# A cross-attention and two-expert feed-forward kernel on one core: GpSimd centres four tiles, bias tables filled by DMA, the last unit in plain fp32, engine orders written anew

## The chip, the core and the metric

The kernel runs on one core of a Trainium2 chip. A core has a matrix engine (TensorE, PE in the profile; PEld is its weight load), a vector engine (VectorE, DVE), a scalar engine (ScalarE, ACT), GpSimd (POOL) and a sync engine (SP) that only issues transfers. Each works through its own list of instructions in order; semaphores tie the lists together. The metric is the time of one execution on the device in microseconds; lower is better.

## What is computed

Tokens are x (32 x 64 x 256, so 2048 rows of 256). Each is first layer-normed and attends to the 64 memory rows of its batch entry; then it is layer-normed again and goes through one of two experts, chosen by a gate. Everything is float32.

```
x = x + attention(layernorm(x), ctx, mask)     # softmax(q k^T / 16) k, 64 keys, masked
y = layernorm(x)
s = y @ Wg.T                                    # two gate scores per token
h0 = gelu(y @ W0a.T + b0a);  out0 = h0 @ W0b.T + b0b   # 256 -> 512 -> 256
h1 = relu(y @ W1a.T + b1a);  out1 = h1 @ W1b.T + b1b
x = x + (out0 if argmax(s) == 0 else out1)
```

## The kernel before

**Attention** goes over 16 tiles of 128 tokens, in six groups `ATT` (tiles 0-1, 2-3, 4-5, 6-7, 8-11, 12-15). Per tile: DVE takes mean and variance (`first_stats`), ACT writes mean - x (`centre`), PE turns it (`turn_xc`), ACT copies it out of PSUM (`keep_xc_t`), PE makes the scores, DVE takes the maximum, ACT the exponentials, PE turns the probabilities and makes the readout, DVE adds it to x (`add_readout`), and the second mean, the squares and the gate value follow. GpSimd makes 1/sqrt(variance) (`first_scale`, `second_scale`).

**Sorting.** For each group, `flag`, `rank` and `set_place` work out where each token goes in an order sorted by expert: those of expert 0 from the front, those of expert 1 from the back. GpSimd scatters the rows by an indirect transfer (`scatter(t)`) into `routed` in HBM, and SP loads them back in slots of 256 tokens (`reload(s)`), as soon as enough groups are scattered: reload(3) needs the scatter of tile 11, reload(5) that of tile 15.

**Feed-forward** goes over eight slots and nine units. Slot 7 may be mixed, so its second tile is run by unit 8 with the other expert. Per slot, `second_norm` writes the normed rows (DVE for slots 0 and 1, GpSimd for the rest), PE turns them (`turn_x2n`), ACT and DVE split them into a rounded part and a rest (`keep_x2t`, `x2t_low`). Matmuls are run on fp32r operands, rounded float32, three products in place of one: high x high, low weights x high, high x low. Per unit there are two halves q of the hidden width: `first_product(u, q)` (12 matmuls), Gelu on ACT (`bend`), `merge` on DVE, `keep_hi` and `hidden_low` to split the hidden rows, `second_product(u, q)` (12 matmuls). Weights of the unit's expert are copied within SBUF from `wi_all` to one of three buffers `wi_sel` by SP (`choose_weights(u)`: 512 KB for each q, and a bias row between the two); `merge` takes a maximum of both activation branches with a bias table `act_bias`, in which the branch not chosen has a large negative bias. `add_base` and, for slot 7, `take_first` and `take_second` add the rows, and GpSimd stores them by an indirect transfer (`send(s, t)`).

**Orders.** Nothing schedules at run time: each engine's order is the list of calls at the end of its function, planned ahead. PE also runs matmuls on zeros (`keep_warm`) where it would wait. Around the change: `load_biases` (L310, L311) and `biases` (L609 to L612) fill `act_bias` through a small load, a matmul on ones (`spread_b_out`, L1105) and copies; `centre` is L529, `second_norm` on GpSimd L448, `scatter` L439, `send` L454, `reload` L339 and L335, the weight copies L353, `turn_x2n` L1165, the first products L1185 to L1191, the second L1214 to L1222, `take_first` L893 and L896, `take_second` L903.

## Time and profile before

| | us |
|---|---|
| median of 3 runs (lowest, highest) | 100.79 (100.45, 101.75) |
| the profiled execution | 101.35 |
| its span, first to last instruction | 99.6 |
| PE busy | 85.7 |
| DVE busy | 73.6 |
| ACT busy | 68.7 |
| GpSimd busy | 56.5 |

The sums below are made against the profiled execution, which is one run; its time lies 0.56 us over the median. Busy time of an engine counts only where that engine is waited for, so the stretches of the span are read one by one. A line such as L439 is a line of the kernel; a tile's name is that of the buffer, which can be shared: the normed rows x2n lie in `wi`, the output rows in `wo`, the Gelu branch in `xc`, and the last unit's hidden rows in `x2t_hi` and `x2t_lo`.

### The profile page before, as it was taken

What the parts mean: (1) busy time and instruction counts of PE and PEld (TensorE: products, weight loads), DVE (VectorE), ACT (ScalarE), POOL (GpSimd) and SP (SyncE); (2) the same over time, 40 slices, a digit from 0 to 9 for tenths busy, and PEclk for the clock granted to TensorE, in tenths of its full rate; (3) what the DMA queues carried; (4) which work ended last, traced back from release to release, by engine and by line L of the source; (5) the groups of instructions that cost most, each with busy time, mean ns of one, the idle gap of its engine ahead of it and who ended that gap; (6) DMA issues with size and microseconds to landing.
All of it is one profiled execution on the core that took longest, in us unless ns stands there. A gap on an engine that the chain in (4) does not pass through costs nothing.

```text
span 99.6 us, 2744 instructions
## 1 busy us (share of the span) xinstructions
PE 85.7 (86%) x867; PEld 76.5 (77%) x867; DVE 73.6 (74%) x236; ACT 68.7 (69%) x186; POOL 56.5 (57%) x79
## 2 busy tenths in 40 slices
PE   3999877898778895599999999999999999999900
PEld 3976546637547785379998999999999999999800
DVE  5365986999999899987878759559596687573710
ACT  2377899989999999925976855657857466635200
POOL 3970615388838879775047788158976061733150
PEclk9999999999999999958999999999999999999995
DMA  0999999999598229879449995599999961112011
GB/s 29 323 299 329 436 380 413 397 379 381 216 381 274 67 66 366 314 185 399 172 111 328 423 393 184 165 322 359 383 406 366 376 266 64 53 59 105 0 53 53
DMA packets 12593, 25.58 MB, mean 257 GB/s; under 512 B 1698, under 2 KB 6946, under 8 KB 12324
## 3 DMA queue, kind: packets, MB, share of 16 engines
q1 hardware_dynamic: 10994, 21.18, 58.7%
q0 software_dynamic: 1536, 4.23, 11.8%
q8 instruction: 7, 0.11, 0.5%
q14 instruction: 6, 0.05, 0.1%
q10 hardware_dynamic: 50, 0.00, 0.0%
HBM read 10.53 MB, written 4.23 MB: 148 GB/s over the span
## 4 chain that ended last, share of the span: by engine, by line
PE 49%; ACT 17%; DMA 9%; DVE 9%; SPq 7%; issue 4%; POOLq 1%; POOL 1%; ACTq 0%
DMA x_sb<-x 9%; PE ps_hid L1185 8%; PE ps_hid L1187 7%; PE ps_hid L1191 7%; PE ps_y L1214 7%; PE ps_y L1216 7%; PE ps_y L1222 7%; ACT probs L545 4%; ACT square L558 3%; PE ps_turn L1165 3%; ACT xc L587 3%; DVE wi_all L832 2%; DVE stats L762 2%; SPq L307 2%; SPq L301 2%
## 5 line engine op out<-in xcount | busy, mean ns | idle before, releaser
L454 POOL DMA_INDIRECT out<-wo,slot_rows x16 | 15.5, 971 | 14.2 <-DVE wo L878 7.9
L860 DVE SCALAR_TENSOR_TENSOR ps_hid<-ps_hid,bias_sel,xc 128x256 f32<-128x256 f32 (+1 forms) x36 | 15.2, 472 | 7.0 <-ACT xc L587 6.8
L439 POOL DMA_INDIRECT routed<-rows,place x16 | 17.2, 1073 | 5.7 <-issue 4.0
L587 ACT ACTIVATE xc<-ps_hid,bias_sel 128x256 f32<-128x256 f32 (+1 forms) x36 | 14.5, 459 | 7.9 <-PE ps_hid L1191 7.9
L1185 PE MATMUL ps_hid<-x2t_hi,wi_sel 128*128 128x256 f32 (+1 forms) x72 | 19.0, 296 | 0.0
L1187 PE MATMUL ps_hid<-x2t_hi,wi_sel 128*128 128x256 f32 (+1 forms) x72 | 18.3, 287 | 0.0
L1214 PE MATMUL ps_y<-wo_all,hid_hi 128*128 x64 | 16.0, 283 | 0.0
L1216 PE MATMUL ps_y<-wo_all,hid_hi 128*128 x64 | 15.7, 280 | 0.0
L1185 PEld LDWEIGHTS ps_hid<-x2t_hi,wi_sel 128*128 128x128 f32 x72 | 14.1, 196 | 0.7 <-issue 0.7
L1187 PEld LDWEIGHTS ps_hid<-x2t_hi,wi_sel 128*128 128x128 f32 x72 | 14.1, 196 | 0.0
L871 DVE TENSOR_TENSOR hid_lo<-ps_hid,hid_hi 128x512 fp32r<-128x512 f32 x16 | 11.0, 689 | 4.2 <-ACT hid_hi L596 4.0
L596 ACT CAST hid_hi<-ps_hid 128x512 fp32r<-128x512 f32 x16 | 9.4, 585 | 6.9 <-DVE ps_hid L860 6.7
L1077 PE MATMUL ps_y<-zeros 128*128 128x128 bf16 x135 | 11.1, 238 | 1.7 <-POOL ident L460 1.7
L1214 PEld LDWEIGHTS ps_y<-wo_all,hid_hi 128*128 128x128 f32 x64 | 12.1, 190 | 0.0
L1216 PEld LDWEIGHTS ps_y<-wo_all,hid_hi 128*128 128x128 f32 x64 | 12.1, 189 | 0.0
L1191 PE MATMUL ps_hid<-x2t_lo,wi_sel 128*128 128x256 f32 (+1 forms) x72 | 11.8, 287 | 0.0
L1077 PEld LDWEIGHTS ps_y<-zeros 128*128 128x128 bf16 x135 | 10.0, 109 | 2.1 <-DVE zeros L916 1.6
L1222 PE MATMUL ps_y<-wo_all,hid_lo 128*128 x64 | 10.1, 280 | 0.0
L1191 PEld LDWEIGHTS ps_hid<-x2t_lo,wi_sel 128*128 128x128 f32 x72 | 10.1, 196 | 0.0
L448 POOL TENSOR_SCALAR wi<-slot_rows 128x256 f32<-128x256 f32 x12 | 6.5, 550 | 5.3 <-DMA slot_rows<-routed 5.2
L529 ACT ACTIVATE xc<-x_sb,mean_var 128x256 f32<-128x256 f32 x16 | 7.8, 508 | 1.9 <-DVE mean_var L764 1.8
L762 DVE BATCH_NORM_STATS2 stats<-x_sb 128x6 f32<-128x256 f32 x16 | 6.6, 411 | 3.2 <-DMA x_sb<-x 3.2
(98 smaller groups left out, 176.4 us busy)
## 6 DMA issues: line engine op xcount, KB each, us to landing
wi_sel<-wi_all SPq DMA_DIRECT2D x18, 512.0 KB, 4.5
x_sb<-x SPq DMA_DIRECT2D x8, 256.0 KB, 7.3
ctx_t_sb<-ctx_t SPq DMA_DIRECT2D x8, 256.0 KB, 7.3
ctx_sb<-ctx SPq DMA_DIRECT2D x8, 256.0 KB, 8.6
slot_rows<-routed SPq DMA_DIRECT2D x7, 260.0 KB, 2.8
...
```

The source lines that it names most:

```text
L439: pool.indirect_dma_start(routed, bass.IndirectOffsetOnAxis(ap=place[:, t:t + 1], axis=0), rows[:, t], None).then_inc(scattered[A.a], 16)
L454: pool.indirect_dma_start(out, bass.IndirectOffsetOnAxis(ap=ids, axis=0), out_sb[:, s % 2, t], None).then_inc(stored[s % 2], 16)
L587: last = act.activation(curve[:, q, c, toks_of(u)], hid_ps(u, q)[:, c], ACT.Gelu, bias=bias_sel[:, u % WI_BUFS, 2 * q + c:2 * q + c + 1])
L860: last = dve.scalar_tensor_tensor(out=hid_ps(u, q)[:, c], in0=hid_ps(u, q)[:, c], scalar=bias_sel[:, u % WI_BUFS, k:k + 1], in1=curve[:, q ...
L871: dve.tensor_tensor(hid_of(u, q, 1), hid_ps(u, q), hid_of(u, q, 0).bitcast(F32), ALU.subtract).then_inc(hid_lo_done, 1)
L1077: pe.matmul(ps_y[0][:, 0:P], zeros[:, :], zeros[:, :], start=True, stop=True)
L1185: pe.matmul(dst(c), weight(0, k, c), hi, start=(c == 0 and k == 0), stop=False, skip_group_check=True)
L1187: pe.matmul(dst(c), weight(1, k, c), hi, start=False, stop=False, skip_group_check=True)
L1191: last = pe.matmul(dst(c), weight(0, k, c), x2t_lo[:, s % 2, k, toks_of(u)], start=False, stop=(k == KC - 1), skip_group_check=True)
L1214: pe.matmul(y_of(u, t), hid_of(u, q, 0)[:, c, toks], weight(0, c), start=False, stop=False, skip_group_check=True)
L1216: pe.matmul(y_of(u, t), hid_of(u, q, 0)[:, c, toks], weight(1, c), start=False, stop=False, skip_group_check=True)
L1222: last = pe.matmul(y_of(u, t), hid_of(u, q, 1)[:, c, toks], weight(0, c), start=False, stop=(q == 1 and c == 1), skip_group_check=True)
```

## The change

- `centre` of tiles 4 to 7 goes from ACT to GpSimd, in front of `first_scale` for groups 1 and 2.
- The bias table is filled by three transfers from HBM; b_out is broadcast to 128 rows. The copies on ACT and the matmul on PE go.
- The last unit's weights (`wi_last`, `wo_last`) are loaded from HBM as they are, its rows (`x2t_last`) and hidden rows (`hid_last`) stay unsplit in float32, and its products are plain fp32 matmuls: 4 per first product and 2 per second, in place of 12 and 6. Its keep_hi and hidden_low go.
- The orders of all five engines are new in places.

```diff
@@ -57,6 +57,9 @@
     return next(A for A in ATT if A.end * P >= min(TOK, (s + 2) * GROUP))
 
 
+POOL_TILES = (4, 5, 6, 7)
+
+
 def xattn_ffn(nc, x, ctx, ctx_t, mask, gate_w, w_in, b_in, w_out, b_out, out):
...
         side = sb("side", [P, TILES])
         chosen = sb("chosen", [P, 2])
 
...
+        wi_last = ctx_t_sb[:, 2:4]
         part = wo[:, 2 * TILES:2 * TILES + 1]
...
@@ -307,8 +310,11 @@
                 sp.dma_start(ctx_sb[:, g], ctx[g]).then_inc(ctx_loaded[g], 16)
 
             def load_biases():
-                sp.dma_start(b_in_sb[:, :], b_in).then_inc(b_in_loaded, 16)
-                sp.dma_start(b_out_row[:, :, :], b_out).then_inc(b_out_loaded, 16)
+
+                sp.wait_ge(bias_zero, 2)
+                sp.dma_start(act_bias[:, 0, 0:EC], b_in[:, 0:EC]).then_inc(biases_loaded, 16)
+                sp.dma_start(act_bias[:, 1, EC:2 * EC], b_in[:, EC:2 * EC]).then_inc(biases_loaded, 16)
+                sp.dma_start(act_bias[:, :, 2 * EC:], b_out.broadcast_to((P, E, D))).then_inc(biases_loaded, 16)
 
             def load_wi():
                 sp.dma_start(wi[:, :, :], w_in).then_inc(wi_loaded, 16)
@@ -342,19 +348,30 @@
             def choose_weights(u):
                 if u < WI_BUFS:
                     sp.wait_ge(wi_lo_done, E)
-                    sp.wait_ge(bias_ready, 3)
+                    sp.wait_ge(biases_loaded, 48)
                 else:
                     sp.wait_ge(first_done, 2 * (u - WI_BUFS + 1))
                     sp.wait_ge(curve_done, 2 * (u - WI_BUFS + 1))
                     sp.wait_ge(hid_done, 2 * (u - WI_BUFS + 1))
                     sp.wait_ge(y_set, u - WI_BUFS + 1)
                 b = u % WI_BUFS
+                if u == UNITS - 1:
+                    sp.wait_ge(scores_done, len(ATT))
                 for q in range(2):
-                    sp.dma_start(wi_sel[:, b:b + 1, q].bitcast(F32), wi_all[:, bass.ds(expert_of[u], 1), q].bitcast(F32)
-                                 ).then_inc(wi_chosen[b][q], 16)
+                    if u == UNITS - 1:
+                        sp.dma_start(wi_last[:, q].unsqueeze(1),
+                                     w_in.rearrange("p k (e q f) -> p e q k f", e=E, q=2)[:, bass.ds(expert_of[u], 1), q]
+                                     ).then_inc(wi_last_loaded[q], 16)
+                    else:
+                        sp.dma_start(wi_sel[:, b:b + 1, q].bitcast(F32),
+                                     wi_all[:, bass.ds(expert_of[u], 1), q].bitcast(F32)).then_inc(wi_chosen[b][q], 16)
                     if q == 0:
                         sp.dma_start(bias_sel[:, b:b + 1], act_bias[:, bass.ds(expert_of[u], 1)]
                                      ).then_inc(bias_chosen[b], 16)
+                if u == UNITS - 1:
+                    sp.dma_start(wo_last[:, :, :].unsqueeze(1),
+                                 w_out.rearrange("p (e c) d -> p e c d", e=E)[:, bass.ds(expert_of[u], 1)]
+                                 ).then_inc(wo_last_loaded, 16)
 
             load_x(0)
@@ -400,12 +417,12 @@
             choose_weights(4)
             choose(5)
             reload(5)
+            choose_weights(5)
             choose(6)
             reload(6)
-            choose_weights(5)
+            choose_weights(6)
             choose(7)
             reload(7)
-            choose_weights(6)
             choose_weights(7)
             choose_weights(8)
@@ -447,6 +464,13 @@
                 for t in range(TILES):
                     pool.tensor_scalar(x2n[:, s % 2, t], rows_of(s)[:, t, 0:D], rows_of(s)[:, t, NM2:NM2 + 1],
                                        rows_of(s)[:, t, RS2:RS2 + 1], ALU.add, ALU.mult).then_inc(x2n_done, 1)
+
+            def centre(t):
+                pool.wait_ge(aggr_done, t + 1)
+                if t >= 4:
+                    pool.wait_ge(xc_turned, (t - 4) // 2 + 1)
+                pool.tensor_scalar(xc[:, t % 4], x_sb[:, t], mean_var[:, t, 0:1], -1.0, ALU.subtract, ALU.mult
+                                   ).then_inc(xc_pool_done, 1)
 
             def send(s, t):
@@ -470,7 +494,11 @@
             pool.affine_select(out=before_me[:, :], in_=ones_bf[:, :], compare_op=ALU.is_gt, fill=0.0, base=0,
                                pattern=[[1, P]], channel_multiplier=-1).then_inc(before_ready, 1)
             first_scale(ATT[0])
+            centre(4)
+            centre(5)
             first_scale(ATT[1])
+            centre(6)
+            centre(7)
             first_scale(ATT[2])
             first_scale(ATT[3])
...
@@ -574,6 +602,12 @@
                     act.wait_ge(first_done, 2 * (s - 1))
                 act.copy(x2t_hi[:, s % 2], ps_turn[:, :]).then_inc(x2t_hi_done, 1)
 
+            def keep_last():
+
+                act.wait_ge(x2_turned, SLOTS)
+                act.copy(x2t_last[:, :, :], ps_turn[:, :].rearrange("p (k n) -> p k n", k=KC)[:, :, P:]
+                         ).then_inc(x2t_last_done, 1)
+
             def bend(u, q):
@@ -591,9 +625,9 @@
             def keep_hi(u, q):
                 n = 2 * u + q
                 act.wait_ge(hid_done, n + 1)
-                if 0 < u < UNITS - 1:
+                if u:
                     act.wait_ge(second_done, n - 1)
-                act.copy(hid_of(u, q, 0), hid_ps(u, q)).then_inc(hid_hi_done, 1)
+                act.copy(hid_of(q, 0), hid_ps(u, q)).then_inc(hid_hi_done, 1)
 
@@ -602,15 +636,6 @@
             def wo_hi(e):
                 act.wait_ge(wo_loaded, 16)
                 act.copy(wo_all[:, e, 0], wo[:, e * EC:(e + 1) * EC]).then_inc(wo_hi_done[e], 1)
-
-            def biases():
-                act.wait_ge(b_in_loaded, 16)
-                act.wait_ge(bias_zero, 2)
-                act.copy(act_bias[:, 0, 0:EC], b_in_sb[:, 0:EC]).then_inc(bias_ready, 1)
-                act.copy(act_bias[:, 1, EC:2 * EC], b_in_sb[:, EC:2 * EC]).then_inc(bias_ready, 1)
-                act.wait_ge(b_out_spread, 1)
-                act.copy(act_bias[:, :, 2 * EC:], ps_hid[0][:, :].rearrange("p (e d) -> p e d", e=E)
-                         ).then_inc(bias_ready, 1)
 
             def set_y(u):
@@ -636,10 +661,6 @@
             exps(1)
             keep_xc_t(1)
             keep_probs_t(ATT[0])
-            centre(4)
-            centre(5)
-            centre(6)
-            centre(7)
             exps(2)
             exps(3)
             keep_xc_t(2)
...
@@ -857,7 +876,8 @@
                 dve.wait_ge(curve_done, n + 1)
                 for c in range(2):
                     k = EC + 2 * q + c
-                    last = dve.scalar_tensor_tensor(out=hid_ps(u, q)[:, c], in0=hid_ps(u, q)[:, c],
+                    dst = hid_last[:, q, c] if u == UNITS - 1 else hid_ps(u, q)[:, c]
+                    last = dve.scalar_tensor_tensor(out=dst, in0=hid_ps(u, q)[:, c],
                                                     scalar=bias_sel[:, u % WI_BUFS, k:k + 1],
                                                     in1=curve[:, q, c, toks_of(u)],
                                                     op0=ALU.add, op1=ALU.max)
@@ -866,9 +886,9 @@
             def hidden_low(u, q):
                 n = 2 * u + q
                 dve.wait_ge(hid_hi_done, n + 1)
-                if 0 < u < UNITS - 1:
+                if u:
                     dve.wait_ge(second_done, n - 1)
-                dve.tensor_tensor(hid_of(u, q, 1), hid_ps(u, q), hid_of(u, q, 0).bitcast(F32), ALU.subtract
+                dve.tensor_tensor(hid_of(q, 1), hid_ps(u, q), hid_of(q, 0).bitcast(F32), ALU.subtract
                                   ).then_inc(hid_lo_done, 1)
 
...
@@ -1088,7 +1106,10 @@
 
             def turn_xc(p):
                 for t in (2 * p, 2 * p + 1):
-                    pe.wait_ge(xc_done, t + 1)
+                    if t in POOL_TILES:
+                        pe.wait_ge(xc_pool_done, POOL_TILES.index(t) + 1)
+                    else:
+                        pe.wait_ge(xc_done, t + 1 - sum(p < t for p in POOL_TILES))
                     for k in range(KC):
                         last = pe.transpose(ps_turn[:, (t % 2) * D + k * P:(t % 2) * D + (k + 1) * P],
@@ -1099,11 +1120,6 @@
                 pe.wait_ge(gate_row_done, 1)
                 pe.matmul(gate_diff, ones_f[:, :], gate_row[:, :], start=True, stop=True)
                 open_y(1, 2).then_inc(gate_spread, 1)
-
-            def spread_b_out():
-                pe.wait_ge(b_out_loaded, 16)
-                pe.matmul(ps_hid[0][:, :], ones_f[:, :], b_out_row[:, :, :].rearrange("o e d -> o (e d)"),
-                          start=True, stop=True).then_inc(b_out_spread, 1)
 
             def scores(A):
@@ -1168,9 +1184,20 @@
 
             def first_product(u, q):
                 n, s = 2 * u + q, min(u, SLOTS - 1)
-                pe.wait_ge(wi_chosen[u % WI_BUFS][q], 16 * (u // WI_BUFS + 1))
+                if u < UNITS - 1:
+                    pe.wait_ge(wi_chosen[u % WI_BUFS][q], 16 * (u // WI_BUFS + 1))
                 if u:
                     pe.wait_ge(hid_lo_done, n - 1)
+                if u == UNITS - 1:
+                    pe.wait_ge(wi_last_loaded[q], 16)
+                    pe.wait_ge(x2t_last_done, 1)
+                    for c in range(2):
+                        for k in range(KC):
+                            w = wi_last[:, q, k, c * P:(c + 1) * P]
+                            last = pe.matmul(hid_ps(u, q)[:, c], w, x2t_last[:, k], start=(c == 0 and k == 0),
+                                             stop=(k == KC - 1), skip_group_check=True)
+                    last.then_inc(first_done, 1)
+                    return
                 pe.wait_ge(x2t_hi_done, s + 1)
 
@@ -1207,19 +1234,27 @@
                     pe.wait_ge(wo_lo_done, E)
                 if q == 0:
                     pe.wait_ge(y_set, u + 1)
+                if u == UNITS - 1:
+                    pe.wait_ge(wo_last_loaded, 16)
+                    pe.wait_ge(hid_done, n + 1)
+                    for c in range(2):
+                        last = pe.matmul(y_of(u, 1), hid_last[:, q, c], wo_last[:, 2 * q + c, :], start=False,
+                                         stop=(q == 1 and c == 1), skip_group_check=True)
+                    last.then_inc(second_done, 1)
+                    return
                 pe.wait_ge(hid_hi_done, n + 1)
                 for c in range(2):
...
                     for t in tiles_of(u):
                         toks = slice((t - tiles_of(u)[0]) * P, (t - tiles_of(u)[0] + 1) * P)
-                        last = pe.matmul(y_of(u, t), hid_of(u, q, 1)[:, c, toks], weight(0, c), start=False,
+                        last = pe.matmul(y_of(u, t), hid_of(q, 1)[:, c, toks], weight(0, c), start=False,
                                          stop=(q == 1 and c == 1), skip_group_check=True)
                 last.then_inc(second_done, 1)
...
...
             pe.wait_ge(total_done, 5)
             turn_x2n(1)
+            turn_probs(ATT[5])
+            first_product(0, 1)
             readout(ATT[5])
+            keep_warm(12)
+            end_warm()
             first_product(1, 0)
             second_product(0, 0)
```

The lists of calls of ACT, DVE and PE differ in many more places, among them: on ACT add_up(4) stands ahead of bend(0,0), and a weight cast ahead of squares 6 and 7 has moved behind them; on DVE gate(2) stands ahead of first_stats(8), and set_place(4) and second_norm(1) ahead of the casts' rests; on PE rank(4) stands ahead of first_product(0,0), and turn_x2n(7) ahead of first_product(5,1).

SP's queue behind reload(5), before. The reload of slot 5 is the first row, that of slot 6 the fourth; `slot_rows<-routed 128x2x260` is a reload, 128x260 one half of reload(7), `wi_sel<-wi_all` one half of a weight copy:

```order
L339 DMA slot_rows<-routed 128x2x260
L339 ISA
L339 REGISTER_ALU
L339 DMA slot_rows<-routed 128x2x260
L353 ISA
L353 DMA wi_sel<-wi_all 128x1024
L356 ISA
L356 DMA bias_sel<-act_bias 128x264
L353 ISA
L353 DMA wi_sel<-wi_all 128x1024
L335 ISA x2
L335 DMA slot_rows<-routed 128x260
```

SP's queue from the same place, now:

```order
L345 DMA slot_rows<-routed 128x2x260
L366 ISA
L366 DMA wi_sel<-wi_all 128x1024
L369 ISA
L369 DMA bias_sel<-act_bias 128x264
L366 ISA
L366 DMA wi_sel<-wi_all 128x1024
L345 ISA
L345 REGISTER_ALU
L345 DMA slot_rows<-routed 128x2x260
L366 ISA
L366 DMA wi_sel<-wi_all 128x1024
```

Unit 5's copies (the first wi_sel pair) stood behind reload(6); they now stand ahead of it, and unit 6's, which begin in the last row, ahead of reload(7). Before, reload(7) followed unit 5's copies.

GpSimd from second_scale of group 4 (tiles 8 to 11), before. `routed<-rows` is a scatter, `wi<-slot_rows` a second_norm of one slot's two tiles:

```order
L427 TENSOR_SCALAR var_eps<-x_square 128x4
L430 TENSOR_TENSOR rows<-var_eps,minus_half 128x4
L439 DMA routed<-rows,place 2048x260 x4
L448 TENSOR_SCALAR wi<-slot_rows 128x256 x2
L427 TENSOR_SCALAR var_eps<-x_square 128x4
L430 TENSOR_TENSOR rows<-var_eps,minus_half 128x4
```

The same place now:

```order
L444 TENSOR_SCALAR var_eps<-x_square 128x4
L447 TENSOR_TENSOR rows<-var_eps,minus_half 128x4
L456 DMA routed<-rows,place 2048x260 x3
L465 TENSOR_SCALAR wi<-slot_rows 128x256 x2
L456 DMA routed<-rows,place 2048x260
L444 TENSOR_SCALAR var_eps<-x_square 128x4
L447 TENSOR_TENSOR rows<-var_eps,minus_half 128x4
```

second_norm(2), two tiles, has moved in between scatter(10) and scatter(11).

PE at its end, before: the last four matmuls of second_product(7, 1), then second_product(8, 0), behind which second_product(8, 1) repeats its rows.

```order
L1222 MATMUL ps_y<-wo_all,hid_lo 128x256 x4
L1214 ISA
L1214 MATMUL ps_y<-wo_all,x2t_hi 128x256
L1216 ISA
L1216 MATMUL ps_y<-wo_all,x2t_hi 128x256
L1214 ISA
L1214 MATMUL ps_y<-wo_all,x2t_hi 128x256
L1216 ISA
L1216 MATMUL ps_y<-wo_all,x2t_hi 128x256
L1222 MATMUL ps_y<-wo_all,x2t_lo 128x256 x2
```

PE at its end, now:

```order
L1249 MATMUL ps_y<-wo_all,hid_hi 128x256
L1251 ISA
L1251 MATMUL ps_y<-wo_all,hid_hi 128x256
L1249 MATMUL ps_y<-wo_all,hid_hi 128x256
L1251 MATMUL ps_y<-wo_all,hid_hi 128x256
L1257 MATMUL ps_y<-wo_all,hid_lo 128x256 x4
L1241 MATMUL ps_y<-ctx_t_sb,hid_last 128x256 x4
```

Twelve fp32r matmuls on x2t_hi and x2t_lo have become four on hid_last.

## Rows read from the trace of the kernel before

**Rows 1.** slices of the span: busy tenths in 40 equal slices, PE and DVE

```profile
PE   3999877898778895599999999999999999999900
DVE  5365986999999899987878759559596687573710
```

**Rows 2.** windows: length; busy PE, PEld, DVE, ACT, POOL; clock; DMA share; GB/s

```profile
38.90:40.60 1.70, 0.00 (x0) 0.00 (x0) 1.67 (x6) 1.70 (x5) 1.41 (x2) 1.00 0.99 387
...
43.00:45.80 2.80, 2.80 (x14) 2.80 (x15) 2.60 (x12) 0.03 (x1) 2.31 (x4) 0.52 0.96 305
...
62.00:64.00 2.00, 2.00 (x20) 2.00 (x19) 1.26 (x3) 1.49 (x4) 0.55 (x1) 1.00 0.52 142
```

**Rows 3.** the chain that ended last, its end: start us, us, what

```profile
93.02 0.48 DVE wo L893
...
94.11 0.96 POOL out L454
...
95.35 1.19 POOLq L64
```

**Rows 4.** timeline of PE and DVE, the tail: start us, us, engine line

```profile
88.67 0.22 PE L1185 MATMUL ps_hid<-x2t_hi,wi_sel 128*128 128x128 f32 x1
...
91.29 0.33 PE L1214 MATMUL ps_y<-wo_all,hid_hi 128*128 x1
...
92.28 0.63 PE L1222 MATMUL ps_y<-wo_all,hid_lo 128*128 x4
...
94.83 0.48 DVE L903 SCALAR_TENSOR_TENSOR wo<-ps_y,chosen,wo 128x256 f32<-128x256 f32 x1 [0.66 <-PE ps_y L1222]
```

**Rows 5.** groups by form: count, busy us, mean ns; the last unit's copies

```profile
L596 ACT CAST x2t_hi<-ps_hid 128x256 fp32r<-128x256 f32 x2 | 0.7, 372 | 1.4 <-DVE ps_hid L860 1.4
```

**Rows 6.** timeline of PE: the spread of b_out

```profile
20.26 1.12 PE L1105 MATMUL ps_hid<-b_out_row,ones_f 1*128 1x512 f32 x2
```

**Rows 7.** groups by form: centring, its nearest form on GpSimd, the bias copy

```profile
L529 ACT ACTIVATE xc<-x_sb,mean_var 128x256 f32<-128x256 f32 x16 | 7.8, 508 | 1.9 <-DVE mean_var L764 1.8
...
L448 POOL TENSOR_SCALAR wi<-slot_rows 128x256 f32<-128x256 f32 x12 | 6.5, 550 | 5.3 <-DMA slot_rows<-routed 5.2
...
L612 ACT COPY act_bias<-ps_hid 128x512 f32<-128x512 f32 x1 | 0.6, 599 | 0.0
```

**Rows 8.** timeline of DVE: the shift of tiles 2 and 3, x group 4

```profile
11.68 0.16 DVE L774 TENSOR_TENSOR shift<-minus_max,rstd 128x2 f32<-128x2 f32 x1
...
16.91 0.43 DVE L762 BATCH_NORM_STATS2 stats<-x_sb 128x6 f32<-128x256 f32 x1 [0.74 <-DMA x_sb<-x]
```

**Rows 9.** windows, columns as above: between two landings of x

```profile
16.90:23.90 7.00, 5.81 (x70) 3.71 (x72) 6.78 (x26) 6.64 (x23) 5.02 (x5) 1.00 1.04 390
```

**Rows 10.** timeline of GpSimd, SP and PE: scatter(11), reload(3) and (4), second_norm(3), turn_x2n(3)

```profile
44.01 0.96 POOL L439 DMA_INDIRECT routed<-rows,place  x1 [0.30 <-issue]
...
50.00 1.35 SPq L339 DMA_DIRECT2D slot_rows<-routed  x2
...
52.83 1.09 POOL L448 TENSOR_SCALAR wi<-slot_rows 128x256 f32<-128x256 f32 x2 [1.65 <-DMA slot_rows<-routed]
...
53.53 0.88 PE L1165 MATMUL ps_turn<-ident,wi 128*128 128x128 f32 x4
```

**Rows 11.** timeline of SP, and of PE at turn_x2n(7)

```profile
62.45 1.37 SPq L339 DMA_DIRECT2D slot_rows<-routed  x2
64.09 0.51 SPq L353 DMA_DIRECT2D wi_sel<-wi_all  x1
...
65.38 0.73 SPq L353 DMA_DIRECT2D wi_sel<-wi_all  x1
66.94 1.24 SPq L335 DMA_DIRECT2D slot_rows<-routed  x2
...
74.12 0.60 PE L1165 MATMUL ps_turn<-ident,wi 128*128 128x128 f32 x4
```

**Rows 12.** weight copies wi_sel: issue to landing

```profile
DMA to landing us min/median/max: 3.5/4.5/5.1
```

204 lines of the change are left out of this document (98 added, 106 removed).

## The prediction

> **What bounds the kernel now.** I read the page first, for where each engine is full [rows 1]. PE's slices run at 9 without a gap from the eighteenth slice to the thirty-eighth, that is from about 42 us of the 99.6 to about 94; DVE reads 9 in the middle slices just ahead and only 5 to 8 behind them. So there are three stretches: one of loading and attention up to about 43 us, one where PE is full, and a tail. The windows say it sharper [rows 2]: from 38.90 to 40.60 PE does nothing while DVE is busy 1.67 and ACT 1.70 of 1.70 us; from 43.00 to 45.80 PE is busy throughout but its granted clock is 0.52, the lower of its two levels (1.2 against 2.4 GHz), after that idle time; from 62 to 64 PE is busy 2.00 of 2.00 at full clock, as in every window up to 90. In the last part the chain of waits [rows 3] leaves PE: take_first at 93.02, then GpSimd issues the last two stores at 94.11 and 95.35. A microsecond saved counts in the first stretch only if PE's full stretch starts earlier and never has to wait later on; in the full stretch only if PE's own work shrinks; in the tail directly.
>
> **The tail: the last unit in plain fp32.** Before, its two first products are 24 matmuls; they and the 12 of second(7,1) follow one another, 88.67 to 91.29 for the first 24, and the last four of second(7,1) are issued from 92.28 [rows 4]. Its hidden rows go through a copy on ACT, 0.372 us, and then a subtraction on DVE, twice [rows 5]. Now there are 8 fp32 matmuls of 128 columns and 4 of 256. What does such a matmul cost? The only large one before is the spread of b_out: 512 columns as two passes' instructions, 1.12 us in all with some 0.2 of drain [rows 6], so 0.9 to 1.05 for 512 columns, 0.23 to 0.26 for 128 and 0.45 to 0.53 for 256. The first products fall from 2.62 us to 8 x 0.25 = 2.0, at best 1.8: 0.6 to 0.8 off PE ahead of take_first. The second products were 12 x 0.118 = 1.4 (the last of them follow at 0.12 us each) and become 4 x 0.45 to 0.53 = 1.8 to 2.1, 0.4 to 0.7 more, but the copy and the subtraction between merge and product are gone. take_first needs second(7,1) and, on its engine, merge(8,1); both come 0.6 to 0.8 earlier. take_second needs the last product: before it ran at 94.83 [rows 4]; now second(7,1) is issued by 92.28 + 4 x 0.12 - 0.7 = 92.05, the four products take 1.95, the handover 0.2, so 94.2, 0.6 earlier. The last store could follow the first after 95.35 - 94.11 = 1.24 us [rows 3], so it is take_second or GpSimd, whichever is later, and I take **0.6 us** off the end (0.3 to 1.0). The weights of this unit now come from HBM in three loads instead of two copies, the same 1 MB; they are issued once unit 5 is done and needed some 9 us later, so they cost nothing; without that cover it would be a landing time, 4.5 us for such a copy [rows 12].
>
> **The first stretch: centring, biases, loads.** Four centrings of 0.508 us on ACT become four on GpSimd, where the nearest form (two per-row scalars, same shape) takes 0.550 [rows 7]. But the four sit ahead of first_scale for tiles 2 and 3, whose result the next exps wait for: tile 4's statistics end near 9.6, two centrings take it to 10.75, the scale takes 1.0 (estimates from the four GpSimd rows of that kind, 0.2 and 0.7 us); the shift of tiles 2 and 3 comes at about 11.8, where it now comes at 11.68 [rows 8], so ACT gets idle time and no head start there. The copy that filled the bias table (0.599 us) and two small ones go, about 0.7 us of ACT's full stretch. The price is on the loads: b_out now goes to 128 rows, 256 KB where 2 KB went. The queue is full: from 16.9 to 23.9 it moved 390 GB/s [rows 9], 256 KB in 0.67 us. So everything behind it lands 0.7 us later (bounds 0.3 and 1.2), above all x group 4, for which DVE already waited 0.74 us at 16.91 [rows 8]. The new DVE order puts gate(2), 0.4 us, into that gap, so DVE reaches the same point 0.3 us late, and ACT, whose centre(8) needs those statistics, loses again most of its 0.7. The Trainium skill ("DMA: Bandwidth & Descriptors", Specifications) states that transfers under 512 B are read, modified and written: the two loads of 16 bytes a row would then cost something as well; no row here shows it, and the sum leaves it out.
>
> What does change before 43 us is the order: rank(4) and add_up(4) now stand ahead of bend(0,0) and the table load, so turn_x2n(1) no longer waits for them, and 12 warming matmuls stand after the last readout. PE's idle 1.7 us and the slow clock behind it should go. first(1,0) still needs hidden_low(0,0) and so starts at about 43.1, as now, but at full clock takes 12 x 0.118 = 1.4 us instead of 2.7 [rows 2]. That is **1.2 us** at the entry of the full stretch (0.2 to 1.5).
>
> **Whether PE can keep it.** Each turn_x2n needs rows that were scattered to HBM and read back. Before, turn_x2n(3) started at 53.53 and took 0.88 us, not the 0.60 of turn_x2n(7), because its second tile came off GpSimd only at 53.92 [rows 10], 52.83 + 1.09. That tile waited for reload(3), issued at 50.00, and that for scatter(11), which GpSimd started at 44.01. PE cannot arrive there 1.2 us earlier with profit unless scatter(11) comes earlier, and the change puts second_norm(2), 1.1 us and itself waiting for reload(2), ahead of it. On the other side scatters 4 to 10 come about 1 us earlier, since squares 6 and 7 no longer stand behind two weight casts on ACT. I take reload(3) 0.7 us earlier, 49.3 (bounds: 1.3 earlier, 0.5 later). Scatters 12 to 15 and reload(5) follow at the old distances: reload(5) from 62.45 to 61.75.
>
> Then the SP queue [rows 11]. Before: reload(5) 62.45, reload(6) a microsecond on, the weight copies of unit 5 from 64.09 to 65.38, reload(7) 66.94. Now the copies of units 5 and 6 stand ahead of reload(6) and reload(7). The old steps are 0.65 from a reload to the copy's first half, 1.29 to its second, 1.56 from there to the next reload. So: reload(5) 61.75, halves at 62.4 and 63.7, reload(6) 65.25, halves at 65.9 and 67.2, reload(7) 68.75 and its second tile 69.4, 1.8 later than before. A weight copy lands 4.5 us after its issue in the median [rows 12], here at 71.7, and reload(7) is queued behind it: landed at 71.7 to 72.5, I take 72.0. second_norm(7) takes 1.09, the transposes 0.3: turn_x2n(7) ends at 73.4, and first(5,1), which stood ahead of it and now stands behind, takes 1.41: 74.8. Before, both were done at 74.6 (turn from 74.12). So PE is 0.2 us late, and the 1.2 us of the entry are gone. [...]
>
> **Sum.** +0.2 on PE, -0.6 in the tail: -0.4 us. The profiled execution took 101.35 us (span 99.6), 0.56 over the median of 100.79. So the forecast is 101.35 - 0.4 = 100.95 there and **100.4 us** as a median.
>
> **Rivals.**
> - *Forecast, 0.46*: rows read back too late for the early entry, tail shorter. 99.7 to 101.0.
> - *PE keeps the entry, 0.27*: reload(7) lands by 70.6, reload(3) is issued by 48.8. For it: the DMA engines were busy only 0.52 in 62 to 64 us [rows 2], and turn_x2n(6) and (7) never waited before. Against: the wait in [rows 10], and 1.8 us of queue. Then -1.2 - 0.6 = -1.8, 99.0, and with the best tail 98.5.
> - *The new SP order becomes the bound, slower, 0.13*: reload(7) behind two sets of copies takes the longest landing seen among weight copies, 5.1 us [rows 12], after its own issue at 69.4: 74.5; then turn_x2n(7) ends at 74.5 + 1.4 = 75.9, first(5,1) at 77.3, PE is 2.7 late, less 0.6: 2.1 more, 102.9. It decides from the point where reload(7) lands after 72.4 (0.4 behind the value taken); gain and loss balance there. For it: the copies of units 5 and 6 and three reloads are 3 MB inside 8 us, 380 GB/s, close to what the queue ever moved.
> - *The loads slip more, 0.14*: broadcasting 2 KB to 128 rows costs over 1.5 us on the queue; DVE and ACT, both full, pass it on to merge(0,0), the clock gain is eaten and PE enters as before; with the tail 100.2 to 101.4. This is also the case in which the centring on GpSimd does not do what it says, as ACT only waits longer.
>
> **Chances and range.** Faster by over 2% (under 98.8) needs the second case at its better end: 0.18. Slower by over 2% (over 102.8) is the third case's upper half and what I have not seen: 0.10. Within 2%, about what a measurement of this kernel can tell from no change: 0.72. The range reaches from the middle of the second case to the lower end of the third: 98.8 to 101.8.
>
> **What would show it.** In the changed profile: (1) first(1,0) at a granted clock near 1.0 and under 1.5 us; (2) x group 4 read by DVE near 17.6; (3) PE waiting at turn_x2n(6) and (7) for second_norm on GpSimd, and GpSimd for slot_rows; (4) 8 matmuls of 128 columns at 0.23 to 0.26 us; (5) the last store issued 4 us before the end, as now. It is wrong if PE has no gap from 45 us on (second case), if the gap at turn_x2n(7) is over 1.5 us (third), or if take_second waits long for the four last products.

## The result, and the profile after

The changed kernel takes **105.69 us** in the median (104.67 to 106.22, 4 runs) against 100.80 (100.45 to 101.75, 4 runs) for the kernel before beside it: ratio 1.046, 95% interval 1.035 to 1.056. It is slower by about 4.6%, where 100.4 us were forecast and 98.8 to 101.8 as range. The profiled execution took 104.67 us, its span is 102.9: 3.3 us more than before. A part of the executions of every kernel here is 1 to 5 us longer (the kernel before ranged from 99.9 to 106.1), and the ratios and intervals leave such executions out where they can be told apart.

I cut the span at two points that both kernels have: where PE is done with first_product(1,0), and where it is done with the later of first_product(5,1) and turn_x2n(7). Before, these are 45.84 and 74.72; after, 47.89 and 78.91. So the three stretches changed by **+2.05, +2.14 and -0.9** us.

**First stretch.** Timeline of GpSimd (start us, us, engine line, output<-input, count, [idle before <- releaser]):

```profile
9.45 2.27 POOL L472 TENSOR_SCALAR xc<-x_sb,mean_var 128x256 f32<-128x256 f32 x2 [3.23 <-DVE mean_var L783]
11.81 0.19 POOL L435 TENSOR_SCALAR var_eps<-mean_var 128x2 f32<-128x2 f32 x1
12.08 0.72 POOL L439 TENSOR_TENSOR rstd<-var_eps,minus_half 128x2 f32<-128x2 f32 x1
12.79 2.27 POOL L472 TENSOR_SCALAR xc<-x_sb,mean_var 128x256 f32<-128x256 f32 x2
```

and of DVE, the lines that answer to [rows 8], the second being x group 4:

```profile
12.91 0.37 DVE L793 TENSOR_TENSOR shift<-minus_max,rstd 128x2 f32<-128x2 f32 x1 [1.32 <-POOL rstd L439]
...
18.42 0.43 DVE L781 BATCH_NORM_STATS2 stats<-x_sb 128x6 f32<-128x256 f32 x1 [0.40 <-DMA x_sb<-x]
```

Two centrings take 2.27 us, not the 1.1 of [rows 7]; the shift comes at 12.91 where it came at 11.68, and the statistics of tile 8 at 18.42 where they came at 16.91. The group by form (count, busy us, mean ns) says it for all four, beside the form by which the forecast had priced it:

```profile
L472 POOL TENSOR_SCALAR xc<-x_sb,mean_var 128x256 f32<-128x256 f32 x4 | 4.5, 1145 | 3.2 <-DVE mean_var L783 3.2
...
L465 POOL TENSOR_SCALAR wi<-slot_rows 128x256 f32<-128x256 f32 x12 | 6.5, 548 | 7.4 <-DMA slot_rows<-routed 7.3
```

Windows (length; busy PE, PEld, DVE, ACT, POOL; clock; DMA share; GB/s): PE's clock falls within 30 to 35 us, and PE waits in the middle of what was its full stretch, where [rows 2] had 2.00 of 2.00:

```profile
30.00:35.00 5.00, 4.76 (x39) 3.00 (x40) 3.64 (x20) 3.72 (x12) 4.09 (x6) 0.66 0.83 299
70.00:75.00 5.00, 3.99 (x33) 3.58 (x32) 3.05 (x6) 2.04 (x5) 1.08 (x2) 1.00 0.98 368
75.00:80.00 5.00, 4.68 (x39) 4.27 (x38) 2.35 (x5) 2.45 (x6) 3.32 (x5) 1.00 0.71 267
```

PE's first_product(1,0), first matmul and last four:

```profile
46.24 0.35 PE L1212 MATMUL ps_hid<-x2t_hi,wi_sel 128*128 128x256 f32 x1 [0.36 <-issue]
...
47.26 0.63 PE L1218 MATMUL ps_hid<-x2t_lo,wi_sel 128*128 128x256 f32 x4
```

It now takes 1.65 us to the end of its last matmul, at full clock, where it took 2.92 (42.92 to 45.84); that is the 1.2 us forecast. But it begins 3.3 us later than before.

**Second stretch.** SP's queue, answering to [rows 11] (the slot_rows rows are reload(5), (6) and, in two halves, (7)), then GpSimd's second_norm(5) to (7), then turn_x2n(6) and (7) on PE:

```profile
64.41 0.38 SPq L345 DMA_DIRECT2D slot_rows<-routed  x1
65.06 0.50 SPq L366 DMA_DIRECT2D wi_sel<-wi_all  x1
...
67.78 0.47 SPq L345 DMA_DIRECT2D slot_rows<-routed  x1
68.53 0.95 SPq L366 DMA_DIRECT2D wi_sel<-wi_all  x1
...
72.00 1.49 SPq L341 DMA_DIRECT2D slot_rows<-routed  x2
```

```profile
67.26 1.08 POOL L465 TENSOR_SCALAR wi<-slot_rows 128x256 f32<-128x256 f32 x2 [1.96 <-DMA slot_rows<-routed]
...
71.95 1.08 POOL L465 TENSOR_SCALAR wi<-slot_rows 128x256 f32<-128x256 f32 x2 [2.42 <-DMA slot_rows<-routed]
75.92 1.09 POOL L465 TENSOR_SCALAR wi<-slot_rows 128x256 f32<-128x256 f32 x2 [2.89 <-DMA slot_rows<-routed]
```

```profile
72.64 0.88 PE L1181 MATMUL ps_turn<-ident,wi 128*128 128x128 f32 x4 [0.98 <-POOL wi L465]
...
76.62 0.88 PE L1181 MATMUL ps_turn<-ident,wi 128*128 128x128 f32 x4 [0.29 <-POOL wi L465]
```

Each of the two reloads is in use 3.9 to 4.2 us after its issue (67.78 to 71.95, 72.00 to 75.92), where reload(5), with no weight copy just ahead of it, took 2.85 (64.41 to 67.26). PE waits for both.

**Tail.** PE and DVE, answering to [rows 4], and the chain that ended last, answering to [rows 3]:

```profile
91.45 1.05 PE L1197 MATMUL ps_hid<-x2t_last,ctx_t_sb 128*128 128x128 f32 x8
...
96.14 1.89 PE L1241 MATMUL ps_y<-ctx_t_sb,hid_last 128*128 128x256 f32 x8
```

```profile
98.14 0.48 DVE L923 SCALAR_TENSOR_TENSOR wo<-ps_y,chosen,wo 128x256 f32<-128x256 f32 x1 [0.91 <-PE ps_y L1241]
```

```profile
96.41 0.48 DVE wo L913
97.50 0.96 POOL out L478
98.66 1.19 POOLq L67
```

Each fp32 matmul is two instructions. PE goes on with the next product at 92.34, so four of 128 columns take 0.89 us, 0.22 each; four of 256 take 1.89 to the end of the last, 0.47 each.

### The profile page after: what moved, and what is told of

The parts are those of the page before. It is cut to its first block, busy times and chain, and to the rows that moved or that the text cites. A ratio compares the mean times of both kernels' runs of the same rounds, so it can differ in the third digit from the quotient of the medians.

```text
span 102.9 us, 2762 instructions
## 1 busy us (share of the span) xinstructions
PE 87.3 (85%) x880; PEld 77.2 (75%) x880; DVE 72.8 (71%) x234; ACT 66.3 (64%) x178; POOL 60.2 (58%) x83
## 4 chain that ended last, share of the span: by engine, by line
PE 33%; DMA 19%; SPq 19%; ACT 9%; issue 7%; POOL 5%; DVE 4%; POOLq 1%; DVEq 0%
DMA x_sb<-x 12%; PE ps_y L1249 4%; DMA routed<-rows,place 4%; PE ps_y L1251 4%; PE ps_y L1257 4%; PE ps_hid L1212 4%; PE ps_hid L1214 4%; SPq L366 3%; PE ps_hid L1218 3%; SPq L304 3%; DMA slot_rows<-routed 3%; SPq L310 3%; PE ps_read L1161 3%; POOL routed L456 3%; ACT probs L573 3%
## 5 line engine op out<-in xcount | busy, mean ns | idle before, releaser
L456 POOL DMA_INDIRECT routed<-rows,place x16 | 18.0, 1122 | 6.5 <-issue 4.8
L880 DVE SCALAR_TENSOR_TENSOR ps_hid<-ps_hid,bias_sel,xc 128x256 f32<-128x256 f32 x32 | 14.1, 487 | 7.0 <-ACT xc L621 6.8
L1212 PE MATMUL ps_hid<-x2t_hi,wi_sel 128*128 128x256 f32 x64 | 16.5, 291 | 0.4 <-issue 0.4
L1214 PE MATMUL ps_hid<-x2t_hi,wi_sel 128*128 128x256 f32 x64 | 15.8, 280 | 0.0
L1095 PE MATMUL ps_y<-zeros 128*128 128x128 bf16 x162 | 13.4, 242 | 1.7 <-POOL ident L484 1.7
L1095 PEld LDWEIGHTS ps_y<-zeros 128*128 128x128 bf16 x162 | 11.9, 111 | 2.5 <-DVE zeros L936 1.6
L1212 PEld LDWEIGHTS ps_hid<-x2t_hi,wi_sel 128*128 128x128 f32 x64 | 12.0, 188 | 0.5 <-issue 0.5
L1214 PEld LDWEIGHTS ps_hid<-x2t_hi,wi_sel 128*128 128x128 f32 x64 | 12.0, 188 | 0.0
L1218 PE MATMUL ps_hid<-x2t_lo,wi_sel 128*128 128x256 f32 x64 | 10.1, 279 | 0.0
L573 ACT ACTIVATE probs<-ps_score,shift,rstd 128x64 f32<-128x64 f32 x16 | 6.2, 392 | 4.0 <-DVE shift L793 4.0
L1218 PEld LDWEIGHTS ps_hid<-x2t_lo,wi_sel 128*128 128x128 f32 x64 | 8.7, 188 | 0.0
```

What stands on the lines that cost most here:

```text
L456: pool.indirect_dma_start(routed, bass.IndirectOffsetOnAxis(ap=place[:, t:t + 1], axis=0), rows[:, t], None).then_inc(scattered[A.a], 16)
L880: last = dve.scalar_tensor_tensor(out=dst, in0=hid_ps(u, q)[:, c], scalar=bias_sel[:, u % WI_BUFS, k:k + 1], in1=curve[:, q, c, toks_of(u) ...
L1095: pe.matmul(ps_y[0][:, 0:P], zeros[:, :], zeros[:, :], start=True, stop=True)
L1212: pe.matmul(dst(c), weight(0, k, c), hi, start=(c == 0 and k == 0), stop=False, skip_group_check=True)
L1214: pe.matmul(dst(c), weight(1, k, c), hi, start=False, stop=False, skip_group_check=True)
L1218: last = pe.matmul(dst(c), weight(0, k, c), x2t_lo[:, s % 2, k, toks_of(u)], start=False, stop=(k == KC - 1), skip_group_check=True)
```

## The experiments

Each run stands beside runs of the kernel before on the same chip, and the ratio is to those; the runs were made on three chips, so two experiments are best compared by their ratios. Stretches and rows are from one profiled execution each. Letters: a is made from the changed kernel, b and c from the kernel before, d and e are mixed.

My theory after the trace: three costs, of the centring on GpSimd, of the bias loads and of SP's order, less the tail. The rivals: other new orders are at fault, or only one of the three is.

**a1, SP's order back.**

```diff
-            choose_weights(5)
             choose(6)
             reload(6)
-            choose_weights(6)
+            choose_weights(5)
             choose(7)
             reload(7)
+            choose_weights(6)
```

> The changed kernel with only the order of SP's queue behind reload(5) as before: choose(6), reload(6), the weight copies of unit 5, choose(7), reload(7), the copies of unit 6. Theory: of the 3.3 us that the span of the changed kernel grew, about 2.2 arise between turn_x2n(5) and the end of first_product(5,1), where the copies of units 5 and 6 now stand ahead of the reloads of slots 6 and 7; so this kernel is 1.8 to 2.4 us faster than the changed one, 103.3 to 103.9 us, and PE no longer waits at turn_x2n(6) and (7). Rival (late entry alone): the reloads come late because all of the chain behind the statistics is late, not because of the queue's order; then it stays within 0.4 us of the changed kernel, 105.7.

102.89 us, ratio 1.018 (1.002 to 1.035) against 1.046, 2.8 us under the changed kernel; its second stretch is 29.46 us (47.84 to 77.30) against 31.02. Reload(6), the second of the first row, is used at once; reload(7), still behind one set of copies, is used 4.3 us after its issue, but it is issued 2.45 us earlier and PE does not wait:

```profile
64.90 1.36 SPq L345 DMA_DIRECT2D slot_rows<-routed  x2
69.55 1.10 SPq L341 DMA_DIRECT2D slot_rows<-routed  x2
```

```profile
70.11 1.08 POOL L465 TENSOR_SCALAR wi<-slot_rows 128x256 f32<-128x256 f32 x2
73.84 1.09 POOL L465 TENSOR_SCALAR wi<-slot_rows 128x256 f32<-128x256 f32 x2 [2.65 <-DMA slot_rows<-routed]
```

```profile
75.29 0.60 PE L1181 MATMUL ps_turn<-ident,wi 128*128 128x128 f32 x4
```

The theory holds, with a little more in the time than the 1.8 to 2.4 us expected.

**a2, the centring back on ACT**: `POOL_TILES = ()`, centre(4) to (7) on ACT ahead of exps(2).

> The changed kernel with only the centring of tiles 4 to 7 back on ACT, ahead of the exps of tile 2, as before. Theory: two centrings take GpSimd 2.27 us, not the 1.1 of the forecast, and hold first_scale of tiles 2 and 3; the exps then come 1.4 us late, PE idles and its clock falls at 30 to 35 us. Without it the shift of tiles 2 and 3 is back at 11.7, the granted clock of 30 to 35 us back near 1.0, first_product(0,..) and first_product(1,0) come about 1.2 us earlier (first(1,0) near 45.0), and the time is 1.0 to 1.5 us less, 104.2 to 104.7. Rival: the loads of x set this stretch (x groups 4 and 6 are read 1.5 and 2.5 us late), and GpSimd's delay is hidden behind them; then under 0.3 us, 105.4 to 105.9.

105.78 us, ratio 1.051 (1.039 to 1.063): nothing gained, as the rival had it. The shift is back at 11.14, and then DVE waits for x:

```profile
18.38 0.43 DVE L781 BATCH_NORM_STATS2 stats<-x_sb 128x6 f32<-128x256 f32 x1 [2.48 <-DMA x_sb<-x]
```

**a3, the bias table as before.**

```diff
-                sp.dma_start(act_bias[:, 0, 0:EC], b_in[:, 0:EC]).then_inc(biases_loaded, 16)
-                sp.dma_start(act_bias[:, 1, EC:2 * EC], b_in[:, EC:2 * EC]).then_inc(biases_loaded, 16)
-                sp.dma_start(act_bias[:, :, 2 * EC:], b_out.broadcast_to((P, E, D))).then_inc(biases_loaded, 16)
+                sp.dma_start(b_in_sb[:, :], b_in).then_inc(b_in_loaded, 16)
+                sp.dma_start(b_out_row[:, :, :], b_out).then_inc(b_out_loaded, 16)
```

> The changed kernel with only the bias table filled as before: two small loads, the spread of b_out on PE, three copies on ACT. Theory: the three filling loads cost the queue 1.5 us ahead of x group 4 and 2.5 ahead of x group 6; without them the statistics of tile 8 start near 17.3 instead of 18.4, and those of tile 12 near 24.5 instead of 26.4; ACT pays 0.7 us for the copies; the time is 0.5 to 1.2 us less, 104.5 to 105.2. Rival: the loads are late only because the buffers and issues behind GpSimd's centring are late (SP waits); then the statistics of tile 8 stay near 18.4 and the time is 0 to 0.7 us more, 105.7 to 106.4.

104.73 us, ratio 1.042 (1.030 to 1.054): within the interval of the changed kernel. Neither the theory (17.3) nor the rival (x still late) describes the trace: x is there, and DVE comes late with no wait for it, its shift at 13.13:

```profile
18.19 0.43 DVE L793 BATCH_NORM_STATS2 stats<-x_sb 128x6 f32<-128x256 f32 x1
```

**a4, all three back.**

> The changed kernel with all three undone: SP's order, the centring on ACT, the bias table by way of ACT and PE. What stays are the fp32 last unit and the other new orders (ACT, DVE, PE, scatters). Theory: the three account for all of the loss; the tail gives 1.0 us and the entry at full clock up to 1.2: first_product(1,0) starts at 43.0 to 43.5 at full clock, time 98.8 to 100.0. Rival: the new orders of ACT and DVE cost on their own (casts later, rank and add_up of group 4 ahead of the first products); then first_product(1,0) stays behind 44.5 and the time is 101 to 103.

100.27 us, ratio 0.996 (0.985 to 1.007); span 98.5, stretches ending at 45.38, 74.52 and 98.5:

```profile
16.39 0.43 DVE L793 BATCH_NORM_STATS2 stats<-x_sb 128x6 f32<-128x256 f32 x1 [0.67 <-DMA x_sb<-x]
```

So the three parts are the whole loss, to within the interval; the time lies 0.3 us over the theory's range. But my theory of a sum is wrong for two of them: centring and bias loads are **two limits side by side**. Either alone holds the statistics of tile 8 at 18.2 to 18.4; only without both do they come at 16.39, and PE is through first_product(1,0) 2.5 us earlier. How much earlier differs between executions: e4, the same kernel, and a5, the same up to there, have the statistics at 16.90 and 16.93 and that end at 46.32 and 46.50, 1.4 to 1.6 us before the changed kernel's 47.89.

**b1, only the last unit in fp32**, with first_product(8,0) ahead of second_product(7,0).

> The kernel before with the last unit alone as in the change: its weights from HBM, unsplit rows, plain fp32 products, first_product(8,0) ahead of second_product(7,0). Theory: the stretch from the end of first_product(5,1) to the end of the span took 24.88 us before and 23.97 to 24.00 us in the changed kernel and in two of its variants; so this kernel is 0.9 us faster than before (0.7 to 1.1), with nothing changed ahead of 80 us. Rival: the 0.9 us come from the other new orders of ACT and DVE in that stretch (sets of y, bases, stores); then under 0.3 us.

100.44 us, ratio 0.983 (0.967 to 0.999); third stretch 23.9 us against 24.9. It is the one part that pays. In its trace the clock did not fall at the entry, though PE idled as before (1.76 us ahead of turn_x2n(1)); and yet turn_x2n(7) stands where [rows 11] had it, at 74.12:

```profile
40.00:45.00 5.00, 3.79 (x35) 2.89 (x36) 4.81 (x16) 3.64 (x11) 3.90 (x4) 1.00 0.80 275
```

```profile
43.94 0.63 PE L1224 MATMUL ps_hid<-x2t_lo,wi_sel 128*128 128x256 f32 x4
...
74.08 0.60 PE L1187 MATMUL ps_turn<-ident,wi 128*128 128x128 f32 x4
```

**b2, only the centring on GpSimd.**

> The kernel before with the centring of tiles 4 to 7 on GpSimd alone. In the changed kernel the statistics of tile 8 start at 18.4; with only the centring back on ACT at 18.38, with only the biases back at 18.19, with both back at 16.39. Theory (two limits side by side, the later one counts): centring on GpSimd alone already delays the entry as much as both; statistics of tile 8 near 18.2, first_product(1,0) 1.5 to 2.5 us later than before, the time 1.5 to 2.5 us more than before. Rival (each pays its own part): 0 to 1.2 us more.

102.36 us, ratio 1.005 (1.000 to 1.011). The rival's size: about 0.5%. Statistics of tile 8 at 18.07, yet first_product(1,0) ends at 46.07, 0.2 us later than before (1.5 later than in b1, whose clock did not fall either at the entry). It ends 28.0 us behind those statistics here and 29.5 in the changed kernel (47.89 - 18.42), so the delay weighs more in the new orders.

**b3, only the bias loads.**

> The kernel before with the bias table filled by three loads alone; spread_b_out replaced by nine warming matmuls, biases() gone from ACT. Theory (two limits side by side): x group 4 lands near 18.3 whatever the centring does, DVE waits there 2 us or more, first_product(1,0) is 1.0 to 2.5 us later than before, the time 1.0 to 2.5 us more. Rival (the sum of my forecast): 0.7 us on the queue and 0.7 us less on ACT, within 0.5 us of before.

105.94 us, ratio 1.035 (1.020 to 1.051), about 3.6 us where 1.0 to 2.5 were expected:

```profile
18.97 0.43 DVE L750 BATCH_NORM_STATS2 stats<-x_sb 128x6 f32<-128x256 f32 x1 [2.89 <-DMA x_sb<-x]
```

From 10 to 15 us the DMA engines moved 329 GB/s, in the kernel before 408 (376 in the changed one); they were not idle, but busy 0.94 of the time. SP did not wait ahead of these loads, but issued the load of x group 4 at 9.29, not at 8.13. first_product(1,0) ends at 47.91.

**b4, only SP's order.**

> The kernel before with only the new order of SP's queue: copies of unit 5 ahead of reload(6), copies of unit 6 ahead of reload(7). From the end of first_product(1,0) to the end of first_product(5,1) and turn_x2n(7) the kernels with the old order take 28.9, 29.2 and 29.5 us, those with the new one 31.0, 31.7 and 32.4. Theory: the order alone costs 1.5 to 2.5 us here too, with PE idle at turn_x2n(6) and (7), since their rows come 4 us after an issue behind two sets of copies. Rival: it costs only where PE enters late or where first_product(5,1) stands behind turn_x2n(7), as in the change; here it stands ahead, so under 1.0 us.

104.38 us, ratio 1.027 (1.015 to 1.040), from four executions that lie far apart (101.77, 103.97, 104.78, 106.35). The profiled one is the quickest, and its second stretch of 30.10 us is no longer than that of b1 with the old SP order (30.10); PE waits 0.53 us at turn_x2n(6) and not at turn_x2n(7). So the median speaks for the theory and the trace for the rival, and for the old engine orders it stays open.

**c2, only b_in by two loads of 16 bytes a row.**

> The kernel before with b_in alone loaded straight into the bias table, by two loads of 16 bytes a row in place of one of 32; b_out stays one row, spread by PE. Three loads alone cost 3.9 us in the median and put the statistics of tile 8 at 18.97. Theory (the broadcast of b_out, 256 KB, does it): statistics of tile 8 within 0.4 us of 16.9, time within 0.6 us of before. Rival (the many small packets do it): statistics of tile 8 behind 17.8, 1.5 us or more slower than before.

102.19 us, ratio 1.011 (1.005 to 1.018); statistics of tile 8 at 17.16. The theory holds at that point, and the time lies between the two: the small rows cost about 1%. What is left of b3's 3.5% is put down to the broadcast, which no run has by itself.

**c4, four forms of the centring on GpSimd** (one execution; lines L463, L466, L469, L472 in the order of the tiles).

> The kernel before with the centring of tiles 4 to 7 on GpSimd in four forms, for their durations: tile 4 subtract, mult with two per-row scalars; tile 5 subtract, mult with the mean per row and an immediate -1.0 (as in the change, 1.13 us each there); tile 6 mult by an immediate -1.0, then add of the mean; tile 7 add, mult with two per-row scalars, the form of second_norm (0.55 us), which gives another value than the reference's. Theory (the immediate makes it slow): tiles 4 and 7 near 0.55, tiles 5 and 6 near 1.13. Rival 1 (subtract is slow): tiles 4 and 5 near 1.13, 6 and 7 near 0.55. Rival 2 (the stretch is slow for GpSimd, whatever the form, as DVE is at its statistics): all four near 1.13.

```profile
9.74 1.23 POOL L463 TENSOR_SCALAR xc<-x_sb,mean_var,minus_one 128x256 f32<-128x256 f32 x1 [3.40 <-DVE mean_var L789]
10.97 1.13 POOL L466 TENSOR_SCALAR xc<-x_sb,mean_var 128x256 f32<-128x256 f32 x1
...
13.18 0.48 POOL L469 TENSOR_SCALAR xc<-x_sb,mean_var 128x256 f32<-128x256 f32 x1
13.65 0.55 POOL L472 TENSOR_SCALAR xc<-x_sb,mean_var,minus_one 128x256 f32<-128x256 f32 x1
```

Rival 1 holds: it is the subtract. The same value as mult by -1.0, then add of the mean, takes 0.48 us.

**a5, centring and bias table back, new SP order kept.**

> The changed kernel with the centring and the bias table as before, and the new order of SP's queue kept (the other half of the three undone). From the end of first_product(1,0) to that of first_product(5,1) the kernels with the old SP order take 29 to 30 us, those with the new 31.0 to 32.4. Theory: the order costs 1.5 to 2.5 us wherever PE enters; so 101.8 to 102.8 us against 100.27 with all three undone. Rival: with the early entry it costs under 0.7 us (as in the profiled run of the kernel before with that order alone, span 100.0), so 100.3 to 101.0.

104.01 us, ratio 1.027 (1.019 to 1.034), 3.1% over a4 by the ratios; second stretch 32.17 us (46.50 to 78.67), turn_x2n(5), (6) and (7) all waiting, the last two here:

```profile
71.86 0.88 PE L1198 MATMUL ps_turn<-ident,wi 128*128 128x128 f32 x4 [0.44 <-POOL wi L467]
...
76.37 0.88 PE L1198 MATMUL ps_turn<-ident,wi 128*128 128x128 f32 x4 [0.60 <-POOL wi L467]
```

The theory holds, the size is above it. With a1 it shows what the order costs where turn_x2n(7) stands ahead of first_product(5,1); the other half of b4's rival, that it costs little where it stands behind, is not tested by it.

**d1, b1 with the bias loads behind all other loads.**

> A candidate that should beat both: the kernel before with the fp32 last unit and the bias table filled by the three loads, but issued behind the last load of ctx. Theory: the cost of the loads is only that they stand ahead of x group 4; behind all others they delay nothing, ACT loses 0.7 us of copies, and PE's entry and the read back stay where they are: 99.8 to 100.6, as the kernel with the last unit alone (100.44) or up to 0.5 us better. Rival: they delay choose_weights(0) and the first scatters, and it is 0.5 to 1.5 us slower than that, 100.9 to 101.9.

104.58 us, ratio 1.031 (1.024 to 1.039). x group 4 is in time again (16.68), but choose_weights(0) stands in the queue and waits, and the rows of slot 0 behind it. SP's waits (who for whom: us, times, longest) and PE:

```profile
SPq L350 <- DMA act_bias<-b_out: 3.8, 1, 3.8
```

```profile
37.74 1.09 PE L1170 MATMUL ps_turn<-ident,wi 128*128 128x128 f32 x4 [4.27 <-DVE wi L855]
```

The rival holds, at more than twice its size; of the two places tried for these loads, neither is free.

**e1, a3 and a1 together with the centring as mult, add.**

```diff
-                pool.tensor_scalar(xc[:, t % 4], x_sb[:, t], mean_var[:, t, 0:1], -1.0, ALU.subtract, ALU.mult
+                pool.tensor_scalar(xc[:, t % 4], x_sb[:, t], -1.0, mean_var[:, t, 0:1], ALU.mult, ALU.add
```

> The changed kernel with SP's order and the bias table as before, and the centring kept on GpSimd but as mult by -1.0, then add of the mean (0.48 us a tile in the last look, against 1.13 to 1.23 for subtract, mult). Theory: GpSimd was late through the form alone; the shift of tiles 2 and 3 comes at 11.4 to 11.9, not 12.9 to 13.3, the statistics of tile 8 by 16.9, and the time is within 0.7 us of the kernel with the centring on ACT (e4), 99.6 to 101.0. Rival: any centring ahead of first_scale delays the exps; shift behind 12.4, 1 us or more slower than e4.

100.88 us, ratio **0.986 (0.977 to 0.996)**, the shift at 11.69:

```profile
9.47 1.00 POOL L474 TENSOR_SCALAR xc<-x_sb,mean_var 128x256 f32<-128x256 f32 x2 [3.38 <-DVE mean_var L795]
```

The theory holds: the form was at fault, not the place. Whether the place itself gains anything over e4 the intervals leave open.

**e2, b1 with the centring as mult, add.**

> The kernel before with the fp32 last unit, and the centring of tiles 4 to 7 on GpSimd as mult, add. Theory: the same form question in the old orders: shift at 11.4 to 11.9 and time within 0.5 us of e3, since from 45 to 75 us the rows read back from HBM set PE's pace. Rival: 1 us slower than e3 or more, as the subtract form was (profiled span 101.0 against 99.4).

101.17 us, ratio 0.990 (0.983 to 0.996), as e3; shift at 11.49.

**e3, b1 again, and e4, a4 again.**

> The kernel before with the fp32 last unit alone, once more, in five rounds. Theory: 0.9 us faster than before, ratio 0.988 to 0.993 with an interval that leaves out 1. Rival: the 1.6 us of its first medians were scatter and it is the same as before.

> The changed kernel with SP's order, the centring and the bias table as before, once more, in five rounds. Theory: the other new orders bring nothing beside the fp32 last unit: within 0.5 us of e3. Rival: they carry the entry at full clock through to the end and it is 0.7 us or more faster than e3.

e3: 101.13 us, ratio 0.990 (0.985 to 0.995). e4: 101.21 us, ratio 0.995 (0.987 to 1.003). Both theories hold: the fp32 unit is worth 1%, the other new orders show nothing beside it. e1, e2 and e3 are 1.0 to 1.4% under the kernel before, with intervals that leave out 1 but do not tell them apart.

## Why the prediction was wrong

The terms of the forecast, and beside them what the profiled executions of both kernels show; the last column names the runs that tell the cause.

| Step | forecast, us | measured, us | from |
|---|---|---|---|
| entry, end of first_product(1,0) | -1.2 | +2.05 | after; a2, a3, a4 |
| rows read back, up to turn_x2n(7) and first_product(5,1) | +1.4 | +2.14 | after; a1, a5 |
| tail | -0.6 | -0.9 | after; b1 |

- **The centring (step "0.550 from the nearest form") failed.** The price was taken from another operation, add, where the change subtracts: 1.145 us each. The shift was forecast at 11.8 and came at 12.91. With the form that costs 0.48 to 0.50, e1 has it at 11.69. Putting the centring back took the time from 1.042 (a3) to 1.027 (a5) of the kernel before.
- **The bias loads (0.7 us, bounds 0.3 to 1.2) failed.** I divided 256 KB by the queue's 390 GB/s. With these loads alone the statistics of tile 8 came 2.1 us later (18.97 against 16.91), three times that; with the bias table put back the time went from 1.051 (a2) to 1.027 (a5). The two loads of small rows, which the sum left at nothing, cost 1.1% in c2. The fourth rival (over 1.5 us on the queue) was the right mechanism, but I let the clock gain pay for it and had PE enter as before, where b3 is through first_product(1,0) at 47.91, 2.1 us later.
- **The gain at full clock was read off one run.** first_product(1,0) does run at full clock, sign (1). But b1, b4, b2 and b3, with the old order of PE there and much the same idle time, ran it at full clock too: the 0.52 of [rows 2] was what that execution got, not what the order costs. Against full clock there is no gain left: with neither centring nor bias loads changed, b1 and b4 end it at 44.57 and 44.52, a4, e4 and a5 with the new orders at 45.38, 46.32 and 46.50, later and not earlier.
- **"The rows read back too late for the early entry" was right as a mechanism**: b1 was through first_product(1,0) 1.27 us earlier than the kernel before and had turn_x2n(7) at 74.08, against 74.12. In the changed kernel there was no early entry for it to act on, so the forecast's +1.4 and the measured +2.14 are near each other by luck.
- **The SP order's step failed in the landing.** Issue went nearly as forecast: reload(7) 7.6 us behind reload(5), forecast 7.0. But I let its rows be there 3.25 us after its first issue (68.75 to 72.0) and counted reload(7) alone. They were in use after 3.9, and those of reload(6), also behind a set of copies now, after 4.2. The kernels with the old order and the new other orders need 29.1 to 29.5 us for the stretch (a1, a4, e1, e4), those with the new one 31.0 to 32.4 (after, a2, a3, a5): 1.5 us from the changed kernel to a1, 3.0 from a5 to a4, and about 3% in the time both times. That is the third rival, to which I gave 0.13. The Trainium skill ("DMA: Bandwidth & Descriptors", Queues, rings and completion order) states that a transfer's semaphore rises only after every earlier write of the same DMA engine; the trace fits, 2.8 us for reload(3), issued 5.8 us behind the last copy [rows 10], 3.9 to 4.3 close behind copies here and in a1, but bytes that simply stand in line would give the same picture.
- **The tail was right**, in mechanism and nearly in size: 0.22 and 0.47 us a matmul, forecast 0.23 to 0.26 and 0.45 to 0.53; the last store was issued 4.2 us before the end, sign (5).
- Signs (3) and (5) came. Of (1) the clock came, while the 1.65 us count the end of the last matmul and so lie over 1.5. (2) failed, the group was read at 18.42 and not near 17.6. (4) came just under its lower edge. The measured time of 105.69 lies 3.9 us above the range: the SP order alone, the third rival, was forecast at 102.9, and the late entry came on top of it.

Open: why the broadcast costs so much more than its bytes; it was not tried with the small rows left out. The traces of b3 and of the changed kernel show where to look: from 8 to 10 us the DMA engines were busy throughout (0.89 and 1.07 as the profile counts it, 1.04 before) but moved only 203 and 236 GB/s, against 325 before. That centring alone costs 0.5% in the old orders, so much less than the loads, was seen at the entry (46.07 against 47.91) and not taken apart. What the SP order costs in the old engine orders is open (b4), and so is what sets the clock at the entry in one execution and not in the next.
